# Message passing over a graph with two layer norms: the running sum of squares moves from GpSimd to VectorE

## The diff under test

GpSimd's program in the pass over all rows loses its add of `sq` into `acc[:, 1]` and keeps the gathers. VectorE's program gets the same add for tile j-3 in step j, between the reciprocal and the shift of the mean for tile j+2, and runs one step more at the end.

```diff
--- before.py
+++ after.py
@@ -486,20 +486,8 @@
                     pool.wait_ge(x_loaded[slot], 16 * use + 16)
                     gather(ring[0:rows, slot, :], sum0, node_row, n, rows, x_patched[slot],
                            bounds_check=ET * P - 1, oob_is_err=False)
-                if exists(i, j - 3):
-                    n, slot, use, rows = tile(i, j - 3)
-                    add_squares(n, (j - 3) % 2, rows)
-
-            def add_squares(n, par, rows):
-                pool.wait_ge(S["sq_ready"], n + 1)
-                if not isinstance(n, int) or n > 0:
-                    pool.wait_ge(S["acc2_ready"], n)
-                pool.tensor_tensor(acc[0:rows, 1, :], acc[0:rows, 1, :], sq[0:rows, par, :],
-                                   ALU.add).then_inc(S["acc2_ready"], 1)
-
-            pool.wait_ge(S["acc_zeroed"], 2)
-
-            for n in range(-4, NT + 3):
+
+            for n in range(-4, NT):
                 node_rows(0, n)
 
 
@@ -1000,6 +988,13 @@
                 if exists(i, j + 2):
                     n, slot, use, rows = tile(i, j + 2)
                     reciprocal(n, slot, rows, 0)
+                if exists(i, j - 3):
+                    n, slot, use, rows = tile(i, j - 3)
+                    dve.wait_ge(S["sq_ready"], n + 1)
+                    if steady(i, n, 1):
+                        dve.wait_ge(S["acc2_ready"], n)
+                    dve.tensor_tensor(acc[0:rows, 1, :], acc[0:rows, 1, :], sq[0:rows, (j - 3) % 2, :],
+                                      ALU.add).then_inc(S["acc2_ready"], 1)
                 if exists(i, j + 2):
                     n, slot, use, rows = tile(i, j + 2)
                     shift_of_mean(n, slot, rows, 0)
@@ -1028,7 +1023,7 @@
 
             dve.wait_ge(S["negb_ready"], 1)
             dve.wait_ge(S["acc_zeroed"], 2)
-            node_steps(dve, node_vec, 3, 2)
+            node_steps(dve, node_vec, 3, 3)
 
 
             dve.wait_ge(rows_loaded[0], 16 * (ET // 4 + 1))
```

## The computation

```python
def L0(x, edge, coeffs, src, dst, paths):          # 64 paths over 16 segments of 32
    contrib = coeffs[None, :, None] * x[src].reshape(-1, 16, 32)[:, i1, :] * edge.reshape(-1, 16, 32)[:, i2, :]
    edge_out = zeros.at[:, i3, :].add(contrib)
    return zeros.at[dst].add(edge_out)

def L1(x, src, dst, W, b, gamma, beta):
    agg = segment_sum(x[src], dst); indeg = segment_sum(ones, dst)
    h = where(indeg > 0, agg, x)
    h = relu(h @ W.T + b)
    mean, var = h.mean(axis=0), h.var(axis=0)       # over all nodes
    return (h - mean) * rsqrt(var + 1e-5) * gamma + beta

x = layernorm(x + L0(x, ...))
x = layernorm(x + L1(x, ...))
```

## The kernel as it stood

| | us |
|---|---|
| median of 3 runs | 975.78 |
| lowest to highest | 973.37 to 980.37 |
| profiled execution, its own time | 983.0 |
| profiled execution, span | 981.2 |

### One profiled run, no edit

One profiled execution on the slowest core, in us unless ns is written; L12 is line 12 of the kernel. 1 busy time (PEld: TensorE's weight loads), 2 busy tenths in 40 slices (PEclk: granted clock), 3 DMA queues, 4 the chain that ended last, 5 costly groups with the idle time before them and its releaser, 6 DMA issues.

```text
span 981.2 us, 13368 instructions
## 1 busy us (share of the span) xinstructions
PE 644.4 (66%) x2292; PEld 405.9 (41%) x2292; DVE 736.1 (75%) x1757; ACT 431.2 (44%) x976; POOL 510.5 (52%) x463
## 2 busy tenths in 40 slices
PE   0003205504426148888888888878589999999998
PEld 0003103303324137666676667666355633333322
DVE  2577887888875637998888988998577656777765
ACT  3002302322515045666666566665477523434434
POOL 4746837587563024655655565655655452444440
PEclk9998656857759579999999998999799989999999
DMA  6735307607328056666666665664688757888885
GB/s 235 205 87 171 108 1 205 213 11 201 122 48 264 0 177 222 216 209 206 219 221 207 206 224 193 219 216 156 182 274 272 247 164 240 271 273 276 269 265 193
DMA packets 96164, 188.59 MB, mean 192 GB/s; under 512 B 18026, under 2 KB 18232, under 8 KB 95742
## 3 DMA queue, kind: packets, MB, share of 16 engines
q1 hardware_dynamic: 69470, 130.01, 38.8%
q0 software_dynamic: 26656, 58.21, 21.9%
HBM read 129.16 MB, written 83.78 MB: 217 GB/s over the span
## 4 chain that ended last, share of the span: by engine, by line
DMA 25%; issue 23%; PE 23%; DVE 13%; DVEq 10%; ACT 3%; SPq 2%; POOL 1%; ACTq 0%; POOLq 0%
DMA ring<-in_x 9%; DMA ring<-sum,node_row 9%; DVEq L937 7%; DVE arena L939 5%; DMA ring<-z_d,cols_i 4%; DVE arena L947 4%; DMA ring<-x_d 3%; PE p_sum L679 3%; PE p_t L679 2%; PE p_t L651 2%; DVE stat L975 2%; PE p_sum L651 2%; DVEq L956 2%; PE p_z L679 2%; PE p_z L651 2%
## 5 line engine op out<-in xcount | busy, mean ns | idle before, releaser
L939 DVE SCALAR_TENSOR_TENSOR arena<-arena 128x320 f32 (+1 forms) x320 | 153.8, 482 | 79.3 <-issue 66.9
L420 POOL DMA_INDIRECT ring<-sum,node_row x79 | 88.2, 1117 | 145.9 <-DMA ring<-in_x 116.6
L420 POOL DMA_INDIRECT arena<-sum,node_row x79 | 78.5, 993 | 111.0 <-DVE arena L1090 93.8
L947 DVE TENSOR_TENSOR arena<-arena 128x320 f32 (+1 forms) x320 | 133.9, 419 | 0.7
L783 ACT ACTIVATE stdv<-mv,epsc 128x1 f32<-128x1 f32 (+1 forms) x158 | 46.4, 294 | 197.8 <-DVE mv L979 197.7
L599 PE MATMUL p_z<-W_hi,x_hi 128*128 128x512 f32 (+1 forms) x316 | 129.7, 410 | 0.0
L600 PE MATMUL p_z<-W_lo,x_hi 128*128 128x512 f32 (+1 forms) x316 | 128.8, 408 | 0.0
L596 PE MATMUL p_z<-W_hi,x_lo 128*128 128x512 f32 (+1 forms) x316 | 96.8, 430 | 48.2 <-DVE x_lo L998 47.7
L497 POOL TENSOR_TENSOR acc<-acc,sq 128x512 f32<-128x512 f32 (+1 forms) x79 | 103.4, 1308 | 14.8 <-ACT sq L787 12.9
L558 PE MATMUL p_z<-ring,ident 128*128 128x256 f32 x80 | 26.9, 468 | 126.0 <-DMA ring<-in_x,cols_i 123.0
L1026 DVE SCALAR_TENSOR_TENSOR acc<-arena,noedge,acc 128x512 f32<-128x512 f32 (+1 forms) x79 | 94.3, 1194 | 11.8 <-DVE stat L975 3.4
(11 more groups left out here) (169 smaller groups left out, 1471.2 us busy)
## 6 DMA issues: line engine op xcount, KB each, us to landing
ring<-in_x SPq DMA_DIRECT2D x78, 256.0 KB, 3.1
x_d<-ring SPq DMA_DIRECT2D x78, 256.0 KB, 3.0
z_d<-arena SPq DMA_DIRECT2D x78, 256.0 KB, 2.3
ring<-x_d SPq DMA_DIRECT2D x78, 256.0 KB, 3.3
sum<-ring SPq DMA_DIRECT2D x60, 256.0 KB, 3.8
out<-xT SPq DMA_DIRECT2D x26, 256.0 KB, 2.7
out<-WT SPq DMA_DIRECT2D x26, 256.0 KB, 2.6
out<-acc SPq DMA_DIRECT2D x26, 256.0 KB, 2.6
```

The costliest lines, as they stand in the source:

```text
L420: pool.indirect_dma_start(dest, None, table, bass.IndirectOffsetOnAxis(index[0:rows, at:at + 1], 0), **bounds).then_inc(done, 16)
L939: dve.scalar_tensor_tensor(prod[n % 4].rearrange("p (t s) -> p t s", s=EXT)[:, 0:size, :], part(x_src[k], src, size), coef[:, n:n + 1], pa ...
L947: dve.tensor_tensor(to, to, prod[n % 4].rearrange("p (t s) -> p t s", s=EXT)[:, 0:size, :], ALU.add).then_inc(S["path_step"], 1)
```

## On the chip

Slower: a run takes 2.0% more time than it did.

The changed kernel takes 995.19 us (median of 4 runs, 991.2 to 999.68) beside 974.77 us before (median of 4, one more than the table above): 1.0195 times as long, interval 1.0158 to 1.0232. It is slower by 20.4 us, where +45 us was forecast. The profiled execution took 999.68 us, its span is 997.5 us.

What follows compares the result with a forecast made beforehand. It took a closed loop over VectorE and ScalarE to bound the pass over all rows: 1.68 + 0.08 + 0.62 + 2.32 = 4.70 us a tile against 4.10, times 78 = +47, taken as +45 us. Forecast 1020 us, range 1000 to 1036.

Steps and rivals of the forecast that it cites:

- GpSimd's add had cost VectorE time: Pass over all rows: GpSimd's add stretches VectorE's scalar_tensor_tensor instructions; 0.35 to 0.45 us and 0.3 us a tile come back.
- The returned time is not on the new path: Pass over all rows: the returned contention was part of the old 4.10 us a tile, not of the 4.70 us loop.
- strongest way to the other side: ScalarE runs further ahead, sq is there in time, VectorE's load sum holds: -17 us, 959 us; faster given 0.09.
- The length of the loop: Loop over VectorE and ScalarE in the pass over all rows, summed from one quiet step: 4.70 us a tile.
- x_lo to the end of the squares: From VectorE's x_lo at 545.85 to the end of ScalarE's sq at 547.53 in the quiet step: 1.68 us.
- from there to the add: Signal from ScalarE's finished squares to VectorE's moved add: 0.08 us.
- the add, start to start: The 128x512 add of squares, moved to VectorE, as a link of the loop: 0.62 us.
- nmr to the next x_lo: VectorE from nmr at 546.61 to the next x_lo at 548.93 in the quiet step: 2.32 us.
- The other stages: The later stages, outside the pass over all rows, stay as they are.

## Afterwards

### Why the direction was right and the size was wrong

**The main cause.** The change makes VectorE wait in the middle of its step for squares that ScalarE can write only after VectorE has ended its step before. In the changed kernel VectorE idles 0.81 us ahead of the add in a steady step, until the squares end. Four kernels tell load and wait apart, all with GpSimd's add gone; in the two without the wait the add reads a constant tile in place of the squares. Us a tile in the pass, and whole time (the upper row is one execution each):

| | no wait for the squares | wait for the squares |
|---|---|---|
| add cut to one column | 3.54, 932.05 us | 3.90, 964.31 us |
| full add on VectorE | 3.62, 941.34 us | 4.38, 995.19 us |

The kernel before takes 974.77 us in the set of runs with the changed kernel, 977.2 us in the set with the others, and 4.10 us a tile in its profiled execution, which took 983.0 us. Read along the path from before to after: GpSimd's add goes, 977.2 to 932.05, -45 us; the add on VectorE without a wait, +9 us; the wait, +54 us. That comes to +18 us, beside the measured +20.4, as the two sets have the kernel before 2.4 us apart. The two costs do not add up. Behind the wait the full add costs 4.38 - 3.90 = 0.48 us a tile, because there every bit of work is a link of the loop. Without the wait it costs 0.08: VectorE takes 0.42 us longer from the reciprocal to the clamp (0.73 against 0.31), but waits less for the gather ahead of the row statistics, 0.09 us a tile (4.7 us over 55) against 0.35 (19.0 over 54). No run varies the gather alone, so this last sum is read from the two traces and not shown by an experiment. With the same add moved behind the clamp, when the squares are ready, the kernel took 952.07 us, 0.9737 times before (3.79 us a tile).

**GpSimd's add had cost VectorE time: right.** The prediction held that it stretches VectorE's scalar_tensor_tensor instructions and that 0.65 to 0.75 us a tile comes back. In the trace of before, of 79 masked adds the 53 that overlap a GpSimd add take 1.41 us in the mean and the 26 others 0.75 us; of 75 nmr instructions (the one-column shift of the mean) read from the same timeline the 23 that overlap take 1.16 us and the 52 others 0.16 us. Weighted, that is about 0.44 + 0.31 = 0.75 us a tile. This step of before shows both kinds:

```profile
620.81 0.75 DVE L1026 SCALAR_TENSOR_TENSOR acc<-arena,noedge,acc 128x512 f32<-128x512 f32 x1
...
621.70 1.01 POOL L420 DMA_INDIRECT ring<-sum,node_row  x1 [3.77 <-DMA ring<-in_x]
622.15 0.15 DVE L983 RECIPROCAL rstd<-stdv 128x1 f32<-128x1 f32 x1
622.33 1.73 DVE L988 SCALAR_TENSOR_TENSOR nmr<-mv,rstd 128x1 f32<-128x1 f32 x1
622.73 1.30 POOL L497 TENSOR_TENSOR acc<-acc,sq 128x512 f32<-128x512 f32 x1
623.98 0.68 DVE L1009 TENSOR_TENSOR arena<-arena,negb 128x512 f32 x1
```

A one-column instruction ends at 624.06, 0.03 us after GpSimd's add. With that add gone and no load or wait of substance put in its place, the pass took 3.54 us a tile and not 4.10, so 0.56 us was really returned. The rest is about what the waits for the gather grew by: 0.35 us a tile in that run against 0.17 before (8.9 us over 53 tiles).

```profile
L975 DVE BATCH_NORM_STATS2 stat<-ring 128x6 f32<-128x512 f32 x53 | 36.5, 689 | 9.0 <-DMA ring<-sum,node_row 8.9
L998 DVE TENSOR_TENSOR x_lo<-p_t,x_hi 128x512 fp32r<-128x512 f32 x53 | 34.8, 657 | 2.8 <-ACT x_hi L761 2.8
L983 DVE RECIPROCAL rstd<-stdv 128x1 f32<-128x1 f32 x52 | 7.8, 151 | 1.2 <-ACT stdv L783 1.0
```

TensorE's clock hardly explains the 0.56 us. Before, 0.95 was granted in the stretch 440 to 660 us, but VectorE, which sets the pace, waited there only 3.8 us in all for ScalarE's copy of the turned tile and its root, the waits by which a late TensorE reaches it most directly: 0.07 us a tile. The waits for the gather grew in place of shrinking.

The Trainium skill, "SBUF — State Buffer", section "Who interferes with whom", states that a VectorE instruction with two inputs in SBUF contends with a GpSimd instruction that reads SBUF, and that one with at most one SBUF input, outside its two-port modes, does not. The trace agrees: the stretched ones have two inputs there, while the row statistics, with one, take 0.69 us whether they overlap GpSimd's add (36 times) or not (38 times). The clamp, with two inputs as well, hardly meets it: it stands right behind nmr, which has then waited already.

**The returned time is not on the new path: right.** The stretching is gone (no masked add above 754 ns), and still a tile is longer. VectorE's busy time fell from 194.82 to 170.84 us in 220, so a reading by load alone would have called the change a gain. The prediction gave such a gain, 959 us, as its strongest way to the other side, for the case that the squares are there in time. They were not in the changed kernel; with the add moved behind the clamp, where they are, it took 952.07.

**The length of the loop: the step that failed.** The prediction added up the loop from one step of the trace of before: from the start of x_lo, VectorE's first instruction of a step, to the end of ScalarE's squares, then the add, then from nmr to the next x_lo. It took 4.70 us a tile; measured is 4.42 in a steady step, 4.38 over the pass. The direction, the loop and its members were right; the term from x_lo to the end of the squares was too long:

| term | predicted us | measured us |
|---|---|---|
| x_lo to the end of the squares | 1.68 | 1.51 |
| from there to the add | 0.08 | 0.03 |
| the add, start to start | 0.62 | 0.61 |
| nmr to the next x_lo | 2.32 | 2.27 |
| sum | 4.70 | 4.42 |

The 0.17 us of the first term were a wait for TensorE in the step that was read. That step, 3.08 us long, had TensorE running late (its last product for the tile, the root and the copy that follow, from the timeline of before):

```profile
545.80 0.39 PE L600 MATMUL p_z<-W_lo,x_hi 128*128 128x512 f32 x1
...
545.96 0.30 ACT L783 ACTIVATE stdv<-mv,epsc 128x1 f32<-128x1 f32 x1 [0.87 <-DVE mv L979]
...
546.32 0.59 ACT L773 COPY arena<-p_z 128x512 f32 x1
546.80 0.73 ACT L787 ACTIVATE sq<-arena,noedge 128x512 f32 x1
```

The product ends at 546.19 us and the copy starts 0.36 us after the root. In the changed kernel, where a step has 4.42 us, the last product is over 0.96 us before the copy, and the copy starts 0.20 us after the root. The groups of ScalarE say the same for the whole stretch 440 to 660 us, first before, then after (busy us, mean ns | idle before it):

```profile
L773 ACT COPY arena<-p_z 128x512 f32 x53 | 30.6, 577 | 18.5 <-PE p_z L600 18.3
```

```profile
L761 ACT COPY arena<-p_z 128x512 f32 x50 | 28.3, 566 | 0.0
```

The length of the step does not tell this. The trace of before has 13 steps of 2.9 to 3.2 us by 660 us; in five of them ScalarE's copy starts 0.20 us after the root and the squares end 1.50 us after x_lo, as in this one:

```profile
642.76 0.65 DVE L998 TENSOR_TENSOR x_lo<-p_t,x_hi 128x512 fp32r<-128x512 f32 x1
642.87 0.29 ACT L783 ACTIVATE stdv<-mv,epsc 128x1 f32<-128x1 f32 x1 [1.27 <-DVE mv L979]
643.07 0.57 ACT L773 COPY arena<-p_z 128x512 f32 x1
643.54 0.72 ACT L787 ACTIVATE sq<-arena,noedge 128x512 f32 x1
```

These five come behind steps of 3.60 to 3.85 us; the step that was read and six more, with 0.28 to 0.36 us from root to copy, come behind steps of 3.44 to 3.53 us. So TensorE is late here where the step ahead was short, and in the slower loop it is not. The thirteenth, with 1.05 us, comes behind a step of 4.33 us in which the granted clock was 0.50 (555.7 to 559.1 us).

The 0.08 us from the squares to the add stood in no row of before and measured 0.03. Of the 0.05 us in the last term, nmr to clamp is 0.12 us in the old step and 0.07 in the new one (545.35 to 545.42). In the kernels above, too, it is 0.12 us where nmr follows the reciprocal that it waits for (add behind the clamp) and 0.07 where an add stands between the two. In sum 0.28 to 0.32 us a tile, times 78, is 22 to 25 us; forecast and measured time differ by 25.

**The other stages.** The prediction held that they stay as they are, and they did to a few us: in the profiled executions the last masked add of the pass comes 20.7 us later than before (713.6 and 692.9), the first of the edge pass 17.9 us later.

### What to carry to other kernels

Work moved between engines is priced twice: by the load it adds and takes, and by the place in the program order where its wait lands. If its input comes from an engine that in turn waits for the end of this engine's last step, the wait and all work behind it become a loop that no returned contention shortens; put the work behind others that need no such input. When the length of a new loop is summed from one step of the old trace, check each start in it for what released it: a wait for a third engine that was late only at the old speed does not belong in the sum.

### What the runs showed of the hardware

An instruction of VectorE on one column, 0.16 us alone, took up to 1.73 us beside a GpSimd add of 1.30 us. The ends look like a wait for GpSimd's add to be over, and not like slower running: all 23 nmr instructions that overlap one end 0.02 to 0.03 us after it, and 50 of the 53 masked adds 0.54 to 0.56 us after it, however much earlier they were recorded as started. The other three kept their 0.75 us, and beside one of them GpSimd's add took longest of all, 1.77 us:

```profile
561.36 0.75 DVE L1026 SCALAR_TENSOR_TENSOR acc<-arena,noedge,acc 128x512 f32<-128x512 f32 x1
561.50 1.77 POOL L497 TENSOR_TENSOR acc<-acc,sq 128x512 f32<-128x512 f32 x1 [0.81 <-ACT sq L787]
```

The recorded start of the stretched nmr instruction at 622.33 lies 0.40 us ahead of the start of GpSimd's add, and yet it ended just after it; which of the two asked first can't be read from these rows. The Trainium skill, "Perfetto Trace Analysis", section "GPSIMD Engine Instruction", advises treating a GpSimd instruction's span in a profile as unreliable, which fits this case.
